# Last contraction block of a feed-forward product: 43 rows, or 128 rows filled with ones and zeros

## The chip, the core and the metric

The kernel runs on one core of one Trainium2 chip. The metric is the device time of one execution in microseconds (us). The core has TensorE (PE; its weight loads are listed apart as PEld), VectorE (DVE), ScalarE (ACT), GpSimd (POOL) and SyncE (SP), which issues the transfers. Each has its own instruction stream, and they meet at semaphores.

## The reference, cut to what matters

Five stages work on x of 4 x 512 x 256 fp32: a cross attention, a causal attention with a mixture of experts, a memory attention, a layer norm, and six local layers. The local layers matter here:

```python
FI = int(256 * 4 * 2 / 3)                                  # 682
def ffn_layer(x, g, bln, W1, b1, W2, b2):
    xn = (x - mu) / jnp.sqrt(var + 1e-05) * g + bln
    hg = xn @ W1 + b1
    a, gate = jnp.split(hg, 2, -1)                         # 682 each
    return a * jax.nn.gelu(gate, approximate=False) @ W2 + b2
for i in range(6):
    x = attn_layer(shift_tokens(x), Wqkv[i], ...) + x      # 16 heads of 64, window 64
    x = ffn_layer(shift_tokens(x), ...) + x
```

The second feed-forward product contracts over 682 values and adds the bias b2.

## The kernel before, in words

The 2048 rows of x are 16 tiles of 128 (`NT`); six layers make 96 tiles (`TILES`), worked in 48 pairs (`NP`). `local_layers` is one long block in which each engine runs its own list of steps, `pe_order`, `act_order`, `dve_order`, `pool_order` and `sp_order`. The lists come from `in_time`, which sorts the due times in the table `TIMES`, written by hand for one pair and repeated every 2000 units. Steps of several pairs are thus interleaved: while one pair is in its feed-forward layer, the next is in its attention.

The steps, for a pair: `xT` transposes x and splits it into a high and a low part (L1520, L1661, L1782); `chunk` multiplies it by Wqkv in three products (L1531 to L1533), after which ACT squares and copies (L1672, L1673), DVE and POOL apply the rotation (L1791, L1742, L1743, L1748) and the norm (L1798, L1800, L1751, L1805); `qk` transposes q and k (L1539, copied out by ACT at L1686 and L1688); `scores` (L1551, L1566), whose maximum and difference DVE takes (L1811, L1816); exp (L1691); `probT` (L1574, L1696); `values` (L1588, L1826, L1830); `oT` (L1596, L1701); `project` (L1604) adds the attention's result to x (L1835). Then the transfers `xs` shift x by one row (L1488 to L1491), DVE takes the mean and the variance (L1840, L1842, L1844) with a power on POOL (L1754), `xn` scales (L1847), `xnT` transposes (L1611), `ga` is the first feed-forward product (L1623 to L1625), with gelu on ACT (L1724, L1726) and the gated product on DVE (L1858), which writes `h`; and `ffn` is the second product (L1634), added to x at L1835 as well.

`h` is [128, 6, 256]: 682 values of a pair's 256 rows in `FC` = 6 blocks of 128 partitions. The last block holds `FR` = 42 of them in partitions 0 to 41; partition 42 stays at 1.0 and meets the bias b2 in the same partition of `w2`. So the sixth matmul of a tile reads 43 partitions and the five others read 128. In the trace each of these fp32 matmuls is two weight loads and two matmuls: ten of 128 rows and two of 43 rows for a tile. The first waits for `h_done`, and the last tells `f_full`. In the order of PE, the first `ffn` of a pair stands between two `qk` steps, the second between `oT` and a `chunk`.

PSUM banks go round in three rings: 0 to 3 for `xT`, `chunk`, `scores` and `ga`, 4 and 5 for transposes, 6 and 7 for outputs. A step waits until the earlier user of its bank has been read. The weights of the next layer come in pieces through the three slots of `stage` (L1442 to L1451) and are split by ACT and DVE (L1648, L1778) where the layer changes.

A first small block (L1337 to L1358) fills buffers: seven memsets on POOL, three on DVE, and a copy of the mask; after it all engines meet.

Of the kernel before, what the change touches and what calls it, by code (L numbers as in the profile page):

```python
# [14 lines left out]
P = 128  # L15
B, S, D = 4, 512, 256
# [9 lines left out]
FC = -(-FI // P)  # L26
FR = FI - (FC - 1) * P
# [6 lines left out]
def clear(nc, sems):  # L34

    nums = [s.num for s in sems]
    assert nums == list(range(nums[0], nums[0] + len(nums)))
    nc.gpsimd.sem_clear(range(nums[0], nums[0] + len(nums)))
    nc.all_engine_barrier()
# [1237 lines left out]
def local_layers(nc, mem, w):  # L1277

    with ExitStack() as ctx:
        def sb(name, shape, dt=F32):  # L1280
            return ctx.enter_context(nc.sbuf_tensor("l1_" + name, shape, dt))
# [8 lines left out]
        w2 = sb("w2", [P, FC, D])  # L1290
# [30 lines left out]
        h = sb("h", [P, FC, PAIR])  # L1321
# [14 lines left out]
        with nc.Block() as block:  # L1336
            @block.sync  # L1337
            def _(sp):
                sp.dma_start(mask, w["win_mask"].rearrange("k p q -> p k q")).then_inc(table, 16)

            @block.gpsimd
            def _(pool):
                nc.gpsimd.memset(v_odd[:], 1.0).then_inc(setup, 1)
                nc.gpsimd.memset(v_even[:], 1.0).then_inc(setup, 1)
                nc.gpsimd.memset(minus_half[:], -0.5).then_inc(setup, 1)
                nc.gpsimd.memset(zero[:], 0.0).then_inc(setup, 1)
                nc.gpsimd.memset(stage[:, 1:STAGES], 0.0).then_inc(setup, 1)
                nc.gpsimd.memset(xT_hi[:].bitcast(F32), 0.0).then_inc(setup, 1)
                nc.gpsimd.memset(xT_lo[:].bitcast(F32), 0.0).then_inc(setup, 1)

            @block.vector
            def _(dve):
                nc.vector.memset(h[32:64, FC - 1, :], 1.0).then_inc(setup, 1)
                nc.vector.memset(w1_hi[:].bitcast(F32), 0.0).then_inc(setup, 1)
                nc.vector.memset(w1_lo[:].bitcast(F32), 0.0).then_inc(setup, 1)
                dve.wait_ge(table, 16)
                nc.vector.tensor_copy(mask_bf[:], mask).then_inc(setup, 1)
                dve.wait_ge(setup, 11)  # L1358
        clear(nc, sems.all)

        pe_order = in_time(TIMES["PE"], {})
# [59 lines left out]
        def mixed(t):  # L1421

            return 16 * sum(1 if k % T == 0 else 2 for k in range(t + 1))
# [8 lines left out]
        with nc.Block() as block:  # L1432
# [61 lines left out]
            def _(pe):  # L1494
# [18 lines left out]
                for kind, n in pe_order:  # L1513
                    if kind == "xT":
                        if n >= NT // 2:
                            pe.wait_ge(xf_done, 2 * n + 2 - NT)
                        dst = big(kind, n)
                        for d in range(DC):
                            for k in range(2):
                                mm = nc.tensor.transpose(dst[:, d * PAIR + k * P:d * PAIR + (k + 1) * P], x[:, (2 * n + k) % NT, d * P:(d + 1) * P], ident[:])  # L1520
                        mm.then_inc(xt_full, 1)
                    elif kind == "chunk":
# [5 lines left out]
                        dst = big(kind, n)  # L1528
                        cut = slice(c * S, (c + 1) * S)
                        for d in range(DC):  # L1530
                            nc.tensor.matmul(dst, xT_tile(xT_hi, d, t), wq_hi[:, d, cut], start=(d == 0), stop=False)  # L1531
                            nc.tensor.matmul(dst, xT_tile(xT_hi, d, t), wq_lo[:, d, cut], start=False, stop=False)  # L1532
                            mm = nc.tensor.matmul(dst, xT_tile(xT_lo, d, t), wq_hi[:, d, cut], start=False, stop=(d == DC - 1))  # L1533
                        mm.then_inc(chunk_full, 1)
                    elif kind == "qk":
                        pe.wait_ge(qn_done, n // 2 + 1)
                        dst = transposed(kind, n)
                        for j in range(4):
                            mm = nc.tensor.transpose(dst[:, j * P:(j + 1) * P], qr[:, n % 4, j * P:(j + 1) * P], ident[:])  # L1539
                        mm.then_inc(qk_full, 1)  # L1540
                    elif kind == "scores":
# [11 lines left out]
                        for j in range(GROUP):  # L1553
                            c = GROUP * (n % 2) + j
                            for odd in range(2):
                                for k in range(2):
                                    half = odd ^ k
                                    r, q0 = slice(DH * k, DH * (k + 1)), half * WIN
                                    dst = both[k][q0:q0 + WIN, j * P:(j + 1) * P]
                                    keys = kT[r, c, (t % 2) * P + q0 - WIN:(t % 2) * P + q0 + WIN] if half == 1 or t % 2 == 1 else None  # L1560
                                    if keys is None and t % T == 0:
                                        dst, keys = dst[:, 0:WIN], kT[r, c, 0:WIN]
                                    elif keys is None:
                                        dst = dst.rearrange("p (a b) -> p a b", a=2)
                                        keys = kT[r, c, :].rearrange("p (a b) -> p a b", a=4)[:, 0:4:3, :]
                                    mm = nc.tensor.matmul(dst, qT[r, c, q0:q0 + WIN], keys, start=False, stop=(j == GROUP - 1 and odd == 1),  # L1566
                                                          skip_group_check=True)
                                    if j == GROUP - 1 and odd == 1:
                                        mm.then_inc(s_full, 1)
                    elif kind == "probT":  # L1570
                        pe.wait_ge(exp_done, n + 1)
                        dst = transposed(kind, n)
                        for j in range(4):
                            mm = nc.tensor.transpose(dst[:, j * P:(j + 1) * P], prob[:, n % PROBS, j * P:(j + 1) * P], ident[:])  # L1574
                        mm.then_inc(pt_full, 1)
                    elif kind == "values":


                        t = n // 3
                        pe.wait_ge(pt_read, 4 * t + (2 if n % 3 == 0 else 4))  # L1580
                        if n % 3 == 0:
                            pe.wait_ge(v_mixed, mixed(t))
                        dst = output(kind, n)
                        for s, head in enumerate(heads(n)):
                            g, j = 2 * (head // 8) + head % 2, head % 8 // 2
                            for half, v in ((0, v_even[:, head, 0:DH + 1]), (1, v_odd[:, t % 2, head, 0:DH + 1])):
                                q0 = j * P + half * WIN
                                mm = nc.tensor.matmul(dst[half * WIN:(half + 1) * WIN, s * (DH + 1):(s + 1) * (DH + 1)], probT[:, g, q0:q0 + WIN], v,  # L1588
                                                      start=True, stop=True, skip_group_check=True)
                        mm.then_inc(o_full, 1)  # L1590
                    elif kind == "oT":
                        pe.wait_ge(o_read, 3 * (n // 2) + (2 if n % 2 == 0 else 3))
                        dst = transposed(kind, n)
                        for j in range(4):
                            c = 4 * (n % 2) + j
                            mm = nc.tensor.transpose(dst[:, j * P:(j + 1) * P], o[:, c * P:(c + 1) * P], ident[:])  # L1596
                        mm.then_inc(ot_full, 1)
                    elif kind == "project":
                        if n % NT == 0:
                            pe.wait_ge(wo_in, 16 * (n // NT + 1))  # L1600
                        pe.wait_ge(ot_read, 2 * n + 2)
                        dst = output(kind, n)
                        for c in range(INNER // P):
                            mm = nc.tensor.matmul(dst[:, 0:D], oT[:, c * P:(c + 1) * P], wo[:, c, :], start=(c == 0), stop=(c == INNER // P - 1))  # L1604
                        mm.then_inc(p_full, 1)
                    elif kind == "xnT":
                        pe.wait_ge(xn_done, 2 * n + 2)
                        dst = transposed(kind, n)
                        for d in range(DC):
                            for k in range(2):  # L1610
                                mm = nc.tensor.transpose(dst[:, d * PAIR + k * P:d * PAIR + (k + 1) * P], xs[:, k, d * P:(d + 1) * P], ident[:])  # L1611
                        mm.then_inc(xnt_full, 1)
                    elif kind == "ga":
                        u, i = n // FC, n % FC
                        if i == 0:
                            pe.wait_ge(ylo_done, u + 1)
                        if n % (FC * NT // 2) == 0:
                            pe.wait_ge(w_done, len(PIECES) * (n // (FC * NT // 2) + 1))
                        dst = big(kind, n)
                        for k in range(2 if i < FC - 1 else 1):  # L1620
                            part = dst[:, k * PAIR:(k + 1) * PAIR]
                            for d in range(DC):
                                nc.tensor.matmul(part, w1_block(w1_hi, d, k, i), y_hi[:, d], start=(d == 0), stop=False)  # L1623
                                nc.tensor.matmul(part, w1_block(w1_hi, d, k, i), y_lo[:, d], start=False, stop=False)  # L1624
                                mm = nc.tensor.matmul(part, w1_block(w1_lo, d, k, i), y_hi[:, d], start=False, stop=(d == DC - 1))  # L1625
                        mm.then_inc(ga_full, 1)
                    elif kind == "ffn":
                        if n % NT == 0:
                            pe.wait_ge(w2_in, 48 * (n // NT + 1))
                        pe.wait_ge(h_done, FC * (n // 2 + 1))  # L1630
                        dst = output(kind, n)
                        for i in range(FC):
                            rows_in = P if i < FC - 1 else FR + 1
                            mm = nc.tensor.matmul(dst[:, 0:D], h[0:rows_in, i, (n % 2) * P:(n % 2 + 1) * P], w2[0:rows_in, i, :],  # L1634
                                                  start=(i == 0), stop=(i == FC - 1))
                        mm.then_inc(f_full, 1)

# [420 lines left out]
```

## Time and profile before

| | us |
|---|---|
| time, median of 3 runs | 4444.75 (4441.29 to 4451.57) |
| time of the profiled execution | 4448.08 |
| its span, first to last instruction | 4446.3 |
| local layers in it, about | 1506 to 4425 |
| mean granted TensorE clock | 0.931 |

The span is what the profile shows; the rest of the profiled execution's time, 1.8 us, lies around it. Durations below come from that execution.

### The profile page before, as it was taken

What the parts mean: (1) busy time and instruction counts of PE and PEld (TensorE: products, weight loads), DVE (VectorE), ACT (ScalarE), POOL (GpSimd) and SP (SyncE); (2) the same over time, 40 slices, a digit from 0 to 9 for tenths busy, and PEclk for the clock granted to TensorE, in tenths of its full rate; (3) what the DMA queues carried; (4) which work ended last, traced back from release to release, by engine and by line L of the source; (5) the groups of instructions that cost most, each with busy time, mean ns of one, the idle gap of its engine ahead of it and who ended that gap; (6) DMA issues with size and microseconds to landing.
All of it is one profiled execution on the core that took longest, in us unless ns stands there. A gap on an engine that the chain in (4) does not pass through costs nothing. (4 is left out here: it accounts for less than half of the span.)

```text
span 4446.3 us, 92076 instructions
## 1 busy us (share of the span) xinstructions
PE 3944.3 (89%) x35612; PEld 3179.4 (72%) x35612; DVE 2772.9 (62%) x5684; ACT 2141.5 (48%) x4327; POOL 1790.9 (40%) x1476
## 2 busy tenths in 40 slices
PE   5883888839995399999999999999999999999996
PEld 2652555538884278878888888888887888888885
DVE  2546666654445576677666676677667666766663
ACT  1331666612221255555555555565555555555552
POOL 0000000000001366666665566656656666565561
PEclk9886888859996599999999999999999999999998
DMA  2000000000000210021101110021002100111001
GB/s 84 1 0 11 2 2 2 1 31 28 19 1 11 67 41 21 23 56 40 30 23 30 53 42 23 23 64 39 23 23 55 52 22 23 48 49 29 23 19 52
DMA packets 101804, 131.43 MB, mean 30 GB/s; under 512 B 28540, under 2 KB 73886, under 8 KB 100766
## 3 DMA queue, kind: packets, MB, share of 16 engines
q1 hardware_dynamic: 100878, 121.79, 10.0%
q8 instruction: 266, 4.36, 0.4%
q10 hardware_dynamic: 528, 4.19, 0.2%
q14 instruction: 132, 1.08, 0.1%
HBM read 63.76 MB, written 4.19 MB: 15 GB/s over the span
## 5 line engine op out<-in xcount | busy, mean ns | idle before, releaser
L1751 POOL TENSOR_TENSOR l_norm<-l_norm,l_minus_half 128x16 f32<-128x16 f32 x192 | 603.7, 3144 | 41.3 <-DVE l_norm L1800 30.0
L1531 PE MATMUL psum<-l_wq_hi,l_xT_hi 128*128 128x512 f32 x1152 | 506.9, 440 | 15.1 <-DVE l_xT_lo L1782 13.4
L1748 POOL TENSOR_TENSOR l_qr<-l_qr,l_rot 128x512 f32<-128x512 f32 x384 | 498.1, 1302 | 44.2 <-DVE l_qr L1791 23.1
L1742 POOL TENSOR_TENSOR l_rot<-l_raw,l_turn 128x256 f32<-128x256 f32 x384 | 285.3, 743 | 551.4 <-ACT l_raw L1673 525.8
L1533 PE MATMUL psum<-l_wq_hi,l_xT_lo 128*128 128x512 f32 x1152 | 457.9, 398 | 0.0
L1532 PE MATMUL psum<-l_wq_lo,l_xT_hi 128*128 128x512 f32 x1152 | 456.8, 397 | 0.0
L1696 ACT COPY l_probT<-psum 128x512 f32<-128x512 f32 x384 | 220.6, 588 | 437.9 <-PE psum L1574 437.7
L1672 ACT ACTIVATE l_sq<-psum 128x512 f32<-128x512 f32 x384 | 229.3, 597 | 318.6 <-PE psum L1533 307.4
L94 POOL TENSOR_TENSOR rstd<-rstd,exponent 128x16 f32<-128x16 f32 x5 | 14.5, 2904 | 863.8 <-DVE rstd L82 463.5
L1604 PE MATMUL psum<-l_wo,l_oT 128*128 128x256 f32 x1536 | 347.2, 379 | 0.8 <-ACT l_oT L1701 0.8
L1623 PE MATMUL psum<-l_y_hi,l_w_hi 128*128 128x256 f32 x1056 | 316.9, 300 | 27.2 <-DVE l_h L1858 27.2
L1791 DVE TENSOR_TENSOR l_qr<-psum,l_turn 128x512 f32<-128x512 f32 x384 | 261.4, 681 | 116.7 <-ACT l_raw L1673 116.7
L1604 PEld LDWEIGHTS psum<-l_wo,l_oT 128*128 128x128 f32 x1536 | 291.2, 190 | 44.5 <-ACT l_oT L1701 1.0
L1754 POOL TENSOR_TENSOR l_mv<-l_mv,l_minus_half 128x1 f32<-128x1 f32 x96 | 97.4, 1014 | 502.8 <-DVE l_mv L1844 502.8
L1625 PE MATMUL psum<-l_y_hi,l_w_lo 128*128 128x256 f32 x1056 | 295.0, 279 | 0.0
L1624 PE MATMUL psum<-l_y_lo,l_w_hi 128*128 128x256 f32 x1056 | 294.7, 279 | 0.0
L1811 DVE TENSOR_REDUCE l_smax<-psum 128x4 f32<-128x512 f32 x384 | 245.2, 677 | 76.4 <-PE psum L1566 76.4
L1743 POOL TENSOR_TENSOR l_rot<-l_raw,l_turn 128x256 f32<-128x256 f32 x384 | 291.9, 760 | 0.0
L1634 PE MATMUL psum<-l_w,l_h 128*128 128x256 f32 (+1 forms) x1152 | 285.4, 390 | 1.1 <-DVE l_h L1858 1.1
L1805 DVE TENSOR_TENSOR l_qr<-l_qr,l_norm 128x1024 f32<-128x1024 f32 x192 | 277.2, 1444 | 8.9 <-POOL l_qr L1748 8.7
L1531 PEld LDWEIGHTS psum<-l_wq_hi,l_xT_hi 128*128 128x128 f32 x1152 | 219.1, 190 | 77.3 <-issue 31.3
L1840 DVE BATCH_NORM_STATS2 l_stats<-l_xs 128x6 f32<-128x256 f32 x96 | 41.0, 427 | 351.2 <-DMA l_xs<-x_all 218.4
(269 smaller groups left out, 9784.4 us busy)
## 6 DMA issues: line engine op xcount, KB each, us to landing
l_v_even<-l_v_odd SPq DMA_DIRECT2D x168, 264.0 KB, 3.7
l_stage<-L_ffn_Wqkv SPq DMA_DIRECT2D x72, 256.0 KB, 3.1
ex_w<-L_ffn_w SPq DMA_DIRECT2D x16, 512.0 KB, 5.3
l_wo<-L_ffn_Wo SPq DMA_DIRECT2D x6, 1024.0 KB, 5.5
l_xs<-x_all SPq DMA_DIRECT2D x96, 64.0 KB
l_xs<-x_all SPq DMA_DIRECT2D x96, 63.5 KB
xa_wkv<-L_xattn_Wkv ACTq DMA_DIRECT2D x1, 4096.0 KB
l_stage<-L_ffn_W SPq DMA_DIRECT2D x12, 341.0 KB, 4.3
```

The lines of the kernel that those rows point to most:

```text
L1531: nc.tensor.matmul(dst, xT_tile(xT_hi, d, t), wq_hi[:, d, cut], start=(d == 0), stop=False)
L1532: nc.tensor.matmul(dst, xT_tile(xT_hi, d, t), wq_lo[:, d, cut], start=False, stop=False)
L1533: mm = nc.tensor.matmul(dst, xT_tile(xT_lo, d, t), wq_hi[:, d, cut], start=False, stop=(d == DC - 1))
L1604: mm = nc.tensor.matmul(dst[:, 0:D], oT[:, c * P:(c + 1) * P], wo[:, c, :], start=(c == 0), stop=(c == INNER // P - 1))
L1623: nc.tensor.matmul(part, w1_block(w1_hi, d, k, i), y_hi[:, d], start=(d == 0), stop=False)
L1624: nc.tensor.matmul(part, w1_block(w1_hi, d, k, i), y_lo[:, d], start=False, stop=False)
L1625: mm = nc.tensor.matmul(part, w1_block(w1_lo, d, k, i), y_hi[:, d], start=False, stop=(d == DC - 1))
L1634: mm = nc.tensor.matmul(dst[:, 0:D], h[0:rows_in, i, (n % 2) * P:(n % 2 + 1) * P], w2[0:rows_in, i, :], start=(i == 0), stop=(i == FC - 1))
L1742: nc.gpsimd.tensor_tensor(r3[:, :, 0:HALF], q3[:, :, HALF:DH], sn[:, :, 0:HALF].to_broadcast([P, 8, HALF]), ALU.mult)
L1743: nc.gpsimd.tensor_tensor(r3[:, :, HALF:DH], q3[:, :, 0:HALF], sn[:, :, HALF:DH].to_broadcast([P, 8, HALF]), ALU.mult).then_inc(rot_done, 1)
L1748: nc.gpsimd.tensor_tensor(qr[:, n % 4], qr[:, n % 4], rot[:, n % 2], ALU.add).then_inc(add_done, 1)
L1751: nc.gpsimd.tensor_tensor(norm[:, n % 4], norm[:, n % 4], minus_half[:], ALU.pow).then_inc(pow_done, 1)
```

## The change

The sixth matmul of each tile reads all 128 partitions of `h` and `w2`, like the five others. For that the whole last block of `h` is set to ones instead of partitions 32 to 63, and the last block of `w2` is set to zeros once, ahead of all loads of weights; the loads write partitions 0 to 42 of it as before. The rows 43 to 127 multiply ones by zeros. One memset and one semaphore count are added.

```diff
             @block.vector
             def _(dve):
-                nc.vector.memset(h[32:64, FC - 1, :], 1.0).then_inc(setup, 1)
+                nc.vector.memset(h[:, FC - 1, :], 1.0).then_inc(setup, 1)
+                nc.vector.memset(w2[:, FC - 1, :], 0.0).then_inc(setup, 1)
                 nc.vector.memset(w1_hi[:].bitcast(F32), 0.0).then_inc(setup, 1)
...
-                dve.wait_ge(setup, 11)
+                dve.wait_ge(setup, 12)
...
                         for i in range(FC):
-                            rows_in = P if i < FC - 1 else FR + 1
-                            mm = nc.tensor.matmul(dst[:, 0:D], h[0:rows_in, i, (n % 2) * P:(n % 2 + 1) * P], w2[0:rows_in, i, :],
+                            mm = nc.tensor.matmul(dst[:, 0:D], h[:, i, (n % 2) * P:(n % 2 + 1) * P], w2[:, i, :],
                                                   start=(i == 0), stop=(i == FC - 1))
                         mm.then_inc(f_full, 1)
```

## Rows read from the trace of the kernel before

**Rows 1.** The page: busy time of each engine and its share of the span.

```profile
PE 3944.3 (89%) x35612; PEld 3179.4 (72%) x35612; DVE 2772.9 (62%) x5684; ACT 2141.5 (48%) x4327; POOL 1790.9 (40%) x1476
```

**Rows 2.** Stages: us, busy us of each engine (x instructions), PEclk, DMA, GB/s.

```profile
1700.00:4400.00 2700.00, 2651.12 (x25133) 2206.56 (x25133) 1837.86 (x3236) 1536.29 (x2833) 1625.98 (x1343) 1.00 0.13 35
...
1980.00:1992.00 12.00, 9.25 (x104) 7.57 (x108) 10.28 (x20) 9.65 (x20) 3.53 (x4) 0.86 0.57 154
```

**Rows 3.** Waits, 1700 to 4400: us in total, times, longest.

```profile
ACT l_probT L1696 <- PE psum L1574: 417.0, 206, 5.0
...
PE psum L1623 <- DVE l_h L1858: 26.7, 46, 1.1
...
PE psum L1574 <- ACT l_qT L1686: 10.1, 5, 2.5
```

**Rows 4.** Groups by shape, weight loads: xcount | busy us, mean ns | idle before.

```profile
L1634 PEld LDWEIGHTS psum<-l_w,l_h 128*128 128x128 f32 x960 | 176.4, 192 | 22.0 <-DVE l_h L1858 1.3 <-issue 0.3
L1634 PEld LDWEIGHTS psum<-l_w,l_h 43*128 43x128 f32 x192 | 28.2, 184 | 32.1 <-issue 32.1
```

**Rows 5.** Timeline of a second `ffn`: start us, us, instruction, xcount [idle before].

```profile
3004.02 2.95 PE L1634 MATMUL psum<-l_w,l_h 128*128 128x256 f32 x12
...
3006.27 0.29 PEld L1634 LDWEIGHTS psum<-l_w,l_h 43*128 43x128 f32 x2 [0.33 <-issue]
3006.90 0.19 PEld L1531 LDWEIGHTS psum<-l_wq_hi,l_xT_hi 128*128 128x128 f32 x1 [0.33 <-issue]
...
3007.23 0.40 PE L1532 MATMUL psum<-l_wq_lo,l_xT_hi 128*128 128x512 f32 x1
```

**Rows 6.** Timeline of the same `ffn` in narrow windows of PE.

```profile
3005.53 0.81 PE L1634 MATMUL psum<-l_w,l_h 128*128 128x256 f32 x3
...
3005.96 0.79 PE L1634 MATMUL psum<-l_w,l_h 128*128 128x256 f32 x2
3006.27 0.70 PE L1634 MATMUL psum<-l_w,l_h 43*128 43x256 f32 x2
```

**Rows 7.** Timeline of PE at the `project` that follows.

```profile
3008.40 3.62 PE L1604 MATMUL psum<-l_wo,l_oT 128*128 128x256 f32 x16
3011.66 0.58 PE L1531 MATMUL psum<-l_wq_hi,l_xT_hi 128*128 128x512 f32 x1
3012.09 0.39 PE L1532 MATMUL psum<-l_wq_lo,l_xT_hi 128*128 128x512 f32 x1
```

**Rows 8.** Timeline of PE at a first `ffn`.

```profile
3046.72 0.49 PE L1539 MATMUL psum<-ident,l_qr 128*128 128x128 f32 x3
3047.05 2.95 PE L1634 MATMUL psum<-l_w,l_h 128*128 128x256 f32 x12
...
3050.34 0.48 PE L1531 MATMUL psum<-l_wq_hi,l_xT_hi 128*128 128x512 f32 x1
```

**Rows 9.** Timeline from `scores` to the fourth `ga`.

```profile
3014.75 1.29 DVE L1811 TENSOR_REDUCE l_smax<-psum 128x4 f32<-128x512 f32 x2 [1.56 <-PE psum L1566]
...
3017.16 0.41 DVE L1835 TENSOR_TENSOR x_all<-x_all,psum 128x256 f32<-128x256 f32 x1
...
3023.42 0.43 DVE L1840 BATCH_NORM_STATS2 l_stats<-l_xs 128x6 f32<-128x256 f32 x1 [5.85 <-DMA l_xs<-l_zero]
...
3025.85 0.38 PE L1623 MATMUL psum<-l_y_hi,l_w_hi 128*128 128x256 f32 x1 [0.87 <-DVE l_h L1858]
```

**Rows 10.** Timeline where the layer changes.

```profile
1980.39 0.62 ACT L1648 CAST l_wq_hi<-l_stage 128x512 fp32r<-128x512 f32 x1 [2.33 <-DMA l_stage<-L_ffn_Wqkv]
...
1981.63 1.08 PE L1574 MATMUL psum<-ident,l_prob 128*128 128x128 f32 x4 [2.50 <-ACT l_qT L1686]
```

**Rows 11.** Timeline of the first small block.

```profile
1506.15 0.27 DVE L1353 MEMSET l_h<- 32x256 f32 x1 [0.92 <-PEq L39]
1507.07 2.40 DVE L1354 MEMSET l_w_hi<- 128x2816 f32 x1 [0.65 <-issue]
...
1512.33 0.30 DVE L1357 CAST l_mask_bf<-l_stage 128x384 bf16<-128x384 f32 x1
```

## The prediction

> **What bounds the kernel now.** The page comes first. TensorE is busy for 89% of the span, VectorE for 62%, ScalarE for 48%, GpSimd for 40% [rows 1]. That is an average over unlike stages, so the table of stages is next: from 1700 to 4400 us, which is most of the local layers and holds nearly all the changed matmuls, TensorE has work in flight for 2651 of 2700 us at a granted clock of 1.00, that is 2.4 GHz [rows 2]. Busy matmuls overlap, so a high figure alone does not prove a bound. The table of waits does: others wait for TensorE (ScalarE 417 us for the transposes of L1574 alone), while TensorE's longest entry is 26.7 us, and it is one and the same wait of about 0.55 us in each pair, for the product `h` at L1858, to get a bank for a later `ga` [rows 3]. So over this stretch the time is the sum of the steps from one matmul to the next in TensorE's list, plus a few small waits. What counts for a matmul is therefore not its 0.38 to 0.48 us in the trace but the distance from its start to the next start.
>
> **What a tile pays for the 43 rows.** Among the groups of weight loads, the 960 of 128 rows in this product have 22.0 us of idle time before them, and the 192 of 43 rows have 32.1 us, which no semaphore explains ("issue") [rows 4]. Two loads belong to a tile and only the first can pay for a change of shape, so that is 32.1 / 96 = 0.33 us each. The timeline of one tile shows it: 0.33 us before the first 43-row load, and again 0.33 us before the load that follows, which is a 128-row load of another product [rows 5]. Between equal shapes the next load runs under the present matmul; where the number of rows changes it waits for that matmul to get through.
>
> The distances give the price. In the narrow windows three full matmuls start from 3005.53 and the third of them at 3005.96: 0.43 for two steps, 0.215 each. From there the first 43-row matmul starts at 3006.27, a step of 0.31 [rows 6]. The whole second `ffn` goes from 3004.02 to the start of L1532 at 3007.23: 3.21 us for twelve steps and one 512-column step [rows 5]. The `project` just behind it is the same thing without a change of shape: sixteen fp32 matmuls of the same 128 x 256 form, followed by the same `chunk`, 3008.40 to 3012.09, 3.69 us [rows 7]. Four steps fewer make 3.69 - 4 x 0.215 = 2.83. The change gives back 3.21 - 2.83 = **0.38 us** at each second `ffn`.
>
> The first `ffn` of a pair is followed by four transposes and then a `chunk`: 3047.05 to 3050.34, 3.29 us. A transpose step is (3047.05 - 3046.72) / 3 = 0.11 [rows 8]. The step from the last fp32 instruction into the chunk's first record is short: the sixteenth matmul of `project` starts at 3008.40 + 15 x 0.215 = 3011.63, and L1531 at 3011.66, 0.03 [rows 7]. With 128 rows all through, 12 x 0.215 + 3 x 0.11 + 0.03 = 2.94. It gives back 3.29 - 2.94 = 0.35; the rounding of two decimals leaves 0.34 to 0.35, and I take **0.34**.
>
> 48 x (0.38 + 0.34) = **34.6 us** less in TensorE's list. The last tiles, which run in the tail, have the same two shape changes around them.
>
> On the skill's side, the Trainium skill, TensorEngine Tiling (Array Packing), section Key Properties, says that changing the tiling mode drains the engine; this trace agrees in kind, with 0.33 us at either change. The same skill's TensorE: Matmul & The Clock Gate, section LDWEIGHTS, says that a load is priced by its columns and not by its rows; by that alone the sum would be nothing, and the trace agrees only for the load itself (184 against 192 ns [rows 4]), not for the gaps around it.
>
> **What of it reaches the end.** Time taken out of TensorE's list counts unless the list meets a wait that did not depend on it. The standing wait of each pair is the one at the fourth `ga`. Its chain is in the trace: `scores` ends on TensorE and VectorE starts on it at 3014.75, adds the projection at 3017.16, the shifted copy of x goes through transfers, for which VectorE waits 5.85 us, to 3023.42, then come statistics, norm and product, and TensorE goes on at 3025.85 [rows 9]. Both `ffn` steps lie outside it: one at 3004 ahead of these `scores`, one at 3047 behind. So the chain moves forward as a whole, with its 0.87 us of wait (0.55 in most pairs) unchanged. Nothing is lost there.
>
> Where the layer changes it is otherwise. ScalarE sits idle 2.33 us for a piece of the next weights, the copy of q behind it in its list comes late, and TensorE waits 2.50 us for it [rows 10]; this happens 5 times, 10.1 us in all [rows 3]. The first `ffn` of the pair ends some microseconds ahead of that wait, so what it gives back only makes the wait longer: 5 x 0.34 = 1.7 us lost. In that window the granted clock averages 0.86, so part of it ran at 1.2 GHz [rows 2]; an idle time of 2.8 instead of 2.5 us may shift when that begins. A mean of 0.86 over 12 us costs 12 x 0.14 = 1.7 us against the full clock. Over five layer changes that is up to 8 us which could move either way; I put nothing for it and keep 5 us of it in the range.
>
> **What it adds.** One memset of 128 x 256 on VectorE, and a memset of `h` over 128 partitions instead of 32. VectorE is the one that ends the small block, with the mask copy at 1512.33. The trace has no memset of 128 x 256 there; the nearest, 32 x 256, took 0.27 us, with 0.65 us idle up to the next one [rows 11]. The bounds are 0.2 us, if the idle time belongs to the block's start and a new memset falls into it, and 0.27 + 0.65 = 0.9 us, if each instruction there brings its own. The rows at hand show one memset with such a gap and none without, so I take **0.9**. The 43-row matmul as such is no cheaper: its own step is bound by its 256 columns, and no extra step arises from reading 128 rows, as the ten others show with 0.215. The loads of `w2` and their transfers are untouched.
>
> **The sum.** -34.6 + 1.7 + 0.9 = -32.0 us. The profiled execution took 4448.1 us (span 4446.3 and 1.8 around it), so it would be 4416.1; it lies 3.3 us above the median of the runs. Against the median: 4444.75 - 32.0 = **4412.7**, 0.7% less.
>
> **Rivals.**
> - *Absorbed by half.* Some wait that is now just covered opens when TensorE comes earlier, behind one of the two steps. The candidate is ScalarE's or VectorE's copy of a transposed tile, since these engines work through lists of their own; at the first `ffn` the transposes follow at once. Against it: over 2700 us hardly a TensorE wait is listed besides the one of rows 3, and these engines wait for TensorE, not the reverse. All of the first kind lost: 48 x 0.34 = 16.3, time 4444.75 - 32.0 + 16.3 - 1.7 = 4427. Chance 0.06.
> - *Nothing.* The gap belongs to the end of the product and not to the rows (the last block's operands are written last, or `f_full` is told there). Then the 0.33 us stay and only the memset is left: 4445.6. Against it: `project` tells its semaphore in the same way and has a step of 0.03 behind it [rows 7], and the first gap lies in the middle of a tile. Chance 0.04. The Trainium skill's rule on weight loads cited above, taken for the whole step, would come to the same time.
> - *Slower.* The shifted copy of x is the longest link of a pair's chain, 5.85 us [rows 9], issued by SyncE, which issues the loads of weights and the copies of v in the same list. If the earlier start puts it behind another transfer in each pair, its wait grows; the 0.87 us at the fourth `ga` is no cover, it grows with it. It decides from 32.0 / 48 = 0.67 us per pair on; at 1 us per pair the time is 4444.75 + 48 - 32 = 4461. For it speaks only that transfers vary; against it, that SyncE's orders shift with the rest of the pair. Chance 0.03.
>
> **The numbers.** The forecast has 0.87. Its own range goes from 4444.75 - 34.6 = 4410, less 5 for the clock at layer changes and 2 for the spread of runs, 4403, up to 4424, where a quarter of the 34.6 is absorbed and runs spread by 3. The rivals hold 0.13, so the range 4403 to 4424 may leave them out. What a measurement of this kernel can tell from no change is about 0.2%, 9 us, so below 4436 is faster: forecast and the absorbed case, 0.93; no change 0.04; slower 0.03.
>
> **What would show it.** In the changed kernel's profile there is one group at L1634, 128 rows x 1152, without idle time by "issue" before its loads; from the first start of an `ffn` to the L1532 behind it 2.83 us; a pair of tiles shorter by 0.72 us; the wait at L1623 still near 27 us; the wait at L1574 for L1686 up from 10.1 towards 12 us; the mask copy of the small block later by up to 0.9 us. If the wait at L1623 or a new one grows to 10 us or more, the absorption is real. If a gap of 0.33 stands in the middle of a tile, the reason was not the rows.

## The result, and the profile after

The changed kernel takes 4411.99 us (median of 6 runs, 4410.37 to 4415.06); the kernel before, in 6 runs, takes 4445.09 us. The ratio is 0.9923, 95% interval [0.9912, 0.9934]. Forecast were 4412.7 us. The profiled execution took 4411.69 us, its span 4409.9; before they were 4448.08 and 4446.3.

The line numbers of TensorE's instructions are one higher after the change, up to L1634, which stays. On the page of the changed kernel the busy time of TensorE is 39.5 us less than in [rows 1], and its share of the span is 89% as before, since the gaps between matmuls were counted as busy in the records of the matmuls ahead. The other engines stay where they were:

```profile
PE 3904.8 (89%) x35612; PEld 3189.8 (72%) x35612; DVE 2771.8 (63%) x5685; ACT 2141.4 (49%) x4327; POOL 1791.7 (41%) x1476
```

The groups by shape show it. There is one group of loads at L1634 instead of two, and none of its idle time is "issue"; before, 192 loads of 43 rows had 32.1 us of it [rows 4]:

```profile
L1634 PEld LDWEIGHTS psum<-l_w,l_h 128*128 128x128 f32 x1152 | 212.6, 191 | 26.6 <-DVE l_h L1858 1.3
```

The timeline of TensorE at the first and at the second `ffn` of one pair after the change:

```profile
2970.33 2.76 PE L1634 MATMUL psum<-l_w,l_h 128*128 128x256 f32 x12
...
2973.28 0.47 PE L1532 MATMUL psum<-l_wq_hi,l_xT_hi 128*128 128x512 f32 x1
...
2986.17 2.76 PE L1634 MATMUL psum<-l_w,l_h 128*128 128x256 f32 x12
2988.57 0.58 PE L1532 MATMUL psum<-l_wq_hi,l_xT_hi 128*128 128x512 f32 x1
2988.99 0.39 PE L1533 MATMUL psum<-l_wq_lo,l_xT_hi 128*128 128x512 f32 x1
```

From the first `ffn` to the chunk behind the transposes it is 2973.28 - 2970.33 = 2.95 us, where it was 3.29 [rows 8]; from the second to the second record of the chunk 2988.99 - 2986.17 = 2.82, where it was 3.21 [rows 5]. That is 0.34 and 0.39 us, 0.73 a pair.

The starts of two first `ffn` steps in succession give the period of a pair. After the change:

```profile
3028.76 2.76 PE L1634 MATMUL psum<-l_w,l_h 128*128 128x256 f32 x12
...
3086.93 2.76 PE L1634 MATMUL psum<-l_w,l_h 128*128 128x256 f32 x12
```

Before, the one behind that of [rows 8]:

```profile
3105.94 2.95 PE L1634 MATMUL psum<-l_w,l_h 128*128 128x256 f32 x12
```

3105.94 - 3047.05 = 58.89 us before and 3086.93 - 3028.76 = 58.17 after. Taken over the 47 periods of the trace, the usual one is 58.89 before and 58.14 after, 0.75 us less; only the five where the layer changes (61.5 to 64 us), some beside them and the last ones differ much.

The standing wait of a pair keeps its chain and its length. The timeline from `scores` to the fourth `ga`, after the change, in a pair whose wait is the longer one as in [rows 9]:

```profile
2996.51 1.29 DVE L1811 TENSOR_REDUCE l_smax<-psum 128x4 f32<-128x512 f32 x2 [1.57 <-PE psum L1567]
...
2998.92 0.41 DVE L1835 TENSOR_TENSOR x_all<-x_all,psum 128x256 f32<-128x256 f32 x1
3005.18 0.43 DVE L1840 BATCH_NORM_STATS2 l_stats<-l_xs 128x6 f32<-128x256 f32 x1 [5.85 <-DMA l_xs<-l_zero]
...
3007.08 0.48 DVE L1858 SCALAR_TENSOR_TENSOR l_h<-psum,l_cols,l_gate 128x256 f32<-128x256 f32 x1
...
3007.61 0.38 PE L1624 MATMUL psum<-l_y_hi,l_w_hi 128*128 128x256 f32 x1 [0.87 <-DVE l_h L1858]
```

5.85 and 0.87 us are the same two numbers as before. This is the longer case; in most pairs of both kernels VectorE waits 5.5 us for the transfer. The waits of TensorE from 1700 to 4364 us have no new entry of weight beside those of [rows 3]; four of their rows are:

```profile
PE psum L1624 <- DVE l_h L1858: 25.9, 46, 1.1
PE psum L1575 <- ACT l_qT L1686: 12.6, 5, 3.0
PE psum L1589 <- ACT l_probT L1696: 2.7, 4, 0.8
PE psum L1540 <- ACT l_probT L1696: 2.4, 2, 1.7
```

The small block after the change shows what the added memset costs:

```profile
1503.61 0.27 DVE L1353 MEMSET l_h<- 128x256 f32 x1 [0.93 <-PEq L39]
1503.88 0.27 DVE L1354 MEMSET l_w<- 128x256 f32 x1
1504.69 2.40 DVE L1355 MEMSET l_w_hi<- 128x2816 f32 x1 [0.53 <-issue]
...
1509.95 0.30 DVE L1358 CAST l_mask_bf<-l_stage 128x384 bf16<-128x384 f32 x1
```

From the first memset to the mask copy it is 6.34 us; before it was 6.18 [rows 11]. The memset over 128 partitions takes 0.27 us like that over 32, the second follows at once, and the gap before the next shrinks from 0.65 to 0.53. The memsets cost 0.16 us.

The local layers start at another moment in each execution (1513.8 before, 1511.4 after, between 1504 and 1513 in the experiments), with nothing changed ahead of them but the memsets, 0.16 us. So the clean figure of a profile is the time from the first transpose of the local layers (L1520 or L1521) to the end of the span. Before it is 4446.3 - 1513.8 = 2932.5 us, after it 4409.9 - 1511.4 = 2898.5: 34.0 less. I call it the length of the last stage below. The other 2.4 us between the two spans lie ahead of it and, but for the 0.16 us of the memsets, have nothing to do with the change.

### The profile page after: what moved, and what is told of

The parts are those of the page before. It is cut to its first block and busy times, and to the rows that moved or that the text cites. A ratio compares the mean times of both kernels' runs of the same rounds, so it can differ in the third digit from the quotient of the medians.

```text
span 4409.9 us, 92077 instructions
## 1 busy us (share of the span) xinstructions
PE 3904.8 (89%) x35612; PEld 3189.8 (72%) x35612; DVE 2771.8 (63%) x5685; ACT 2141.4 (49%) x4327; POOL 1791.7 (41%) x1476
## 3 DMA queue, kind: packets, MB, share of 16 engines
q1 hardware_dynamic: 100878, 121.79, 10.1%
## 5 line engine op out<-in xcount | busy, mean ns | idle before, releaser
L1634 PE MATMUL psum<-l_w,l_h 128*128 128x256 f32 x1152 | 265.9, 381 | 1.1 <-DVE l_h L1858 1.1
```

## The experiments

e1 to e4 and e6 ask what the two gaps of a tile belong to, e5 what the memsets do, e7 what the standing wait is. The kernels of a group ran on one chip with the kernel before.

**e1 and e2: 64 or 65 rows.** The changed kernel, with the last block read over fewer partitions. e1 has 64; e2 has 65 in that place:

```diff
+                            rows_in = P if i < FC - 1 else 64
-                            mm = nc.tensor.matmul(dst[:, 0:D], h[:, i, ...], w2[:, i, :],
+                            mm = nc.tensor.matmul(dst[:, 0:D], h[0:rows_in, i, ...], w2[0:rows_in, i, :],
```

> The changed kernel with the last block read over 64 partitions instead of 128 (ones times zeros fill it as before). Shape theory: 64 rows are still a smaller shape than the 128 of the neighbours, so both gaps of 0.33 us return and the time is that of the kernel before plus the small memset, 4445 to 4447 us. Rival, the odd number 43 is what costs (a count that fills no 32-row strip): 64 is a full shape, the gaps stay away, 4412 us.

> The changed kernel with the last block read over 65 partitions instead of 128. If the gap belongs to the shape that the array is set to, and 65 rows need the full one, there is no gap and the time is 4412 us. Rival, any change in the number of rows between neighbours costs the gap: 4445 to 4447 us.

e1: 4444.74 us, ratio to before 1.0 [0.9991, 1.001]; last stage 2930.3 us. e2: 4416.02 us (4408.29 to 4417.51), ratio 0.9933 [0.9916, 0.995]; last stage 2898.3 us, as the changed kernel's. The groups of loads, first of e1 and then of e2:

```profile
L1635 PEld LDWEIGHTS psum<-l_w,l_h 64*128 64x128 f32 x192 | 28.3, 184 | 31.8 <-issue 31.8
```

```profile
L1635 PEld LDWEIGHTS psum<-l_w,l_h 65*128 65x128 f32 x192 | 36.7, 191 | 5.0
```

One row decides. With 64 rows there are 31.8 us of unexplained idle time, 0.33 per tile, and a load of 184 ns; with 65 rows the trace lists none (5.0 us before 192 loads is 0.03 each, and the full loads beside them have as much), and the load takes the 191 ns of a full one, though its neighbours have 128 rows. So neither the odd number nor a difference in rows as such costs the gap. 43 and 64 rows behave as one shape, 65 and 128 as another, and the gap stands where one follows the other. Fewer than 43 rows were not run. That the array is set to another shape in between is the reading that fits; the traces show the rows and the waits, not the setting. Of the 85 padded rows the gain needs 22.

**e3: the short block first.** The kernel before, with the blocks of a tile in the order 5, 0, 1, 2, 3, 4:

```diff
-                        for i in range(FC):
+                        for k, i in enumerate([FC - 1] + list(range(FC - 1))):
...
-                                                  start=(i == 0), stop=(i == FC - 1))
+                                                  start=(k == 0), stop=(k == FC - 1))
```

> The kernel before with the 43-row block taken first instead of last in each tile. Shape theory: a tile still has two changes of shape, one going in from the transposes ahead, one into the first full block, and the sum of the steps is the same, 4445 us within 6. Rival, the gaps belong to the end of the product, where the semaphore is told and the last operands have just been written: the gap in the middle of the tile vanishes with the last block full, and the time falls by 0.2 to 0.4 us a tile, 4407 to 4426 us.

4449.36 us, ratio 1.0008 [0.9998, 1.0017]; last stage 2932.6 us, against 2932.5 before. The timeline of the weight loads at one tile of e3:

```profile
3002.39 0.29 PEld L1634 LDWEIGHTS psum<-l_w,l_h 43*128 43x128 f32 x2 [0.17 <-issue]
3003.01 2.02 PEld L1634 LDWEIGHTS psum<-l_w,l_h 128*128 128x128 f32 x10 [0.33 <-issue]
3005.06 0.19 PEld L1531 LDWEIGHTS psum<-l_wq_hi,l_xT_hi 128*128 128x128 f32 x1
```

The gap has left the end of the tile and stands behind the short block. The one ahead of it is 0.17 and not 0.33 us, where the matmul ahead is now a transpose of 128 columns; the tile as a whole costs the same. The timelines of TensorE at four transposes and the block behind them, in e3 and then in the changed kernel, say why:

```profile
3001.86 0.60 PE L1596 MATMUL psum<-ident,l_o 128*128 128x128 f32 x4
3002.39 0.70 PE L1634 MATMUL psum<-l_w,l_h 43*128 43x256 f32 x2
```

```profile
2969.89 0.60 PE L1540 MATMUL psum<-ident,l_qr 128*128 128x128 f32 x4
2970.33 0.38 PE L1634 MATMUL psum<-l_w,l_h 128*128 128x256 f32 x1
```

From the first transpose to the block it is 0.53 us into a short one and 0.44 into a full one. The 0.09 us between them are also what the step into the short block costs at the end of a tile, 0.31 - 0.215, where the gap is 0.33. The length of the gap is not the price. The rival that tied the gaps to the end of the product falls.

**e4 and e6: one short block more, or another one.** e4 is the kernel before with a second short block, e6 the changed kernel with one short block in the middle. Both leave out 64 products of the contraction:

```diff
-                            rows_in = P if i < FC - 1 else FR + 1
+                            rows_in = FR + 1 if i == FC - 1 else 64 if i == 2 else P
```

```diff
+                            rows_in = 64 if i == 2 else P
```

> The kernel before with a second short block: the third block of each tile is read over 64 of its 128 partitions (64 products of the contraction are left out), apart from the last one of 43. It doubles the suspected cost. Shape theory: two more changes of shape per tile. In the middle of the product each costs the gap of 0.31 - 0.215 = 0.09 us and the exposed load, 0.32 - 0.215 = 0.105 us, so 0.39 us a tile, 96 x 0.39 = 37.6 us less about 1 us absorbed at layer changes: 4481 us, between 4476 and 4486. Rival, nothing but the last block matters: 4445 us or less.

> The changed kernel with its third block read over 64 partitions (64 products of the contraction are left out), the last block full. One short block as in the kernel before, elsewhere in the tile. Shape theory: two changes of shape return, 96 x 0.39 = 37.6 us less about 1 us at layer changes, 4412 + 37 = 4449 us, 4444 to 4453. Rival, the cost was tied to the last block: 4412 us.

e4: 4483.15 us, ratio 1.0087 [1.0068, 1.0107]; last stage 4476.9 - 1507.8 = 2969.1 us, 36.6 longer than before. e6: 4448.9 us, ratio 1.0007 [0.9997, 1.0017]; last stage 2936.7, 38.2 longer than after. The timeline of the loads of one tile in e4 has four gaps:

```profile
3016.63 0.73 PEld L1634 LDWEIGHTS psum<-l_w,l_h 128*128 128x128 f32 x4
3017.69 0.29 PEld L1634 LDWEIGHTS psum<-l_w,l_h 64*128 64x128 f32 x2 [0.33 <-issue]
3018.32 0.73 PEld L1634 LDWEIGHTS psum<-l_w,l_h 128*128 128x128 f32 x4 [0.33 <-issue]
3019.38 0.29 PEld L1634 LDWEIGHTS psum<-l_w,l_h 43*128 43x128 f32 x2 [0.33 <-issue]
3020.01 0.19 PEld L1531 LDWEIGHTS psum<-l_wq_hi,l_xT_hi 128*128 128x128 f32 x1 [0.33 <-issue]
```

A short block in the middle of a tile costs 0.38 to 0.40 us (36.6 / 96 and 38.2 / 96); at the end of it 34.0 / 96 = 0.35 (the timelines above showed 0.34 and 0.39). Two short blocks cost the sum: e4's stage is 70.6 us longer than the changed kernel's. The block of 64 rows does half the multiplications and is the dearer one.

**e5: the memsets alone.** The changed kernel with the 43-row matmul put back:

```diff
+                            rows_in = P if i < FC - 1 else FR + 1
-                            mm = nc.tensor.matmul(dst[:, 0:D], h[:, i, ...], w2[:, i, :],
+                            mm = nc.tensor.matmul(dst[:, 0:D], h[0:rows_in, i, ...], w2[0:rows_in, i, :],
```

> The changed kernel with its two memsets, and the 43-row matmul put back. By the bounds of the prediction the small block is longer by 0.2 to 0.9 us and the rest as before: 4445 to 4446 us, no difference that can be measured. If the memsets (which also fill partitions that nobody read) were part of the gain, the time would lie clearly below 4440.

4446.48 us, ratio 1.0001 [0.9992, 1.0011]. The filling costs nothing that can be measured and gives nothing. Its last stage is 4439.4 - 1508.8 = 2930.6 us, 1.9 less than before for the same steps, e1's is 2.2 less: so much do two profiled executions differ.

**e7: the standing wait.** The changed kernel with one due time of VectorE changed, so that the product of a pair's first `ga` block stands ahead of the statistics:

```diff
     "DVE": {
...
-        "ga": [4829, 4912, 5020, 5153, 5183, 5318],
+        "ga": [4810, 4912, 5020, 5153, 5183, 5318],
```

> The changed kernel with one due time of VectorE moved: the product of the first ga block of a pair (due 4829) at 4810, ahead of the statistics that wait 5.85 us for the shifted copy of x. It tests whether the wait of 0.55 us at L1624 in each pair is a wait behind those statistics. If it is, the 26 us of that wait go, since TensorE's list is the bound everywhere else: 4412 - 25 = 4387 us, and at least 4395 where the next bank (0.65 us behind) takes a part. Rival, the chain through the shifted copy holds the pair in another way (the transposes of the scaled rows wait for it): the wait moves there and the time stays at 4412.

4385.25 us (4380.81 to 4390.08), ratio to the kernel before 0.9868 [0.9852, 0.9885]; last stage 4379.0 - 1504.6 = 2874.4 us, 24.1 less than the changed kernel's. It beats both kernels. The timeline of VectorE at that place, and then the waits of TensorE from 1700 to 4340 us:

```profile
2978.97 0.41 DVE L1835 TENSOR_TENSOR x_all<-x_all,psum 128x256 f32<-128x256 f32 x1
2981.54 0.48 DVE L1858 SCALAR_TENSOR_TENSOR l_h<-psum,l_cols,l_gate 128x256 f32<-128x256 f32 x1 [2.16 <-ACT l_gate L1724]
2985.21 0.43 DVE L1840 BATCH_NORM_STATS2 l_stats<-l_xs 128x6 f32<-128x256 f32 x1 [3.19 <-DMA l_xs<-l_zero]
```

```profile
PE psum L1575 <- ACT l_qT L1686: 13.1, 5, 2.9
...
PE psum L1624 <- DVE l_h L1858: 0.6, 2, 0.3
```

The product starts 2.57 us behind the sum of x, inside the time in which VectorE had waited for the transfer, and the statistics start as early as they did (6.24 us behind that sum, against 6.26 in the changed kernel). TensorE's wait goes from 25.9 to 0.6 us, and the stage is shorter by nearly all of it.

## Why the prediction was right

**The bound.** "The time is the sum of the steps from one matmul to the next in TensorE's list" was right. Three kernels show it. e4 puts 37.6 us into the list by the expectation and the stage grows by 36.6; e2 takes out what the changed kernel does and the stage is as short as its own, 2898.3 us; e7 takes out a wait of 25.3 us and the stage shrinks by 24.1.

**The price.** Forecast: 0.34 and 0.38 us per `ffn`, 34.6 us in all. Measured in the timeline: 0.34 and 0.39. The steady period fell by 0.75 us a pair; 0.73 of it are these two. That the reason is the number of rows read (43 or 64 against 65 or 128) and not the block, its place or its contents is shown by e1 to e6. Two readings of the prediction were too simple. It let the load wait "where the number of rows changes"; e2 changes it from 128 to 65 and pays nothing. And it called the 43-row matmul's own step bound by its 256 columns; that step is 0.32 us and not 0.215 (the last section has the row). The forecast took whole distances between starts, which hold that excess, and so did not suffer.

**The chain at the fourth `ga`.** It moved forward as a whole, as said, with 25.9 us of wait instead of 26.7. e7 adds what the prediction left unsaid: the wait of 5.85 us (5.5 in most pairs) for the transfer did not hold the pair at all, except through the place of one product in VectorE's list.

**The layer changes.** Forecast: 1.7 us lost there, with the wait at L1574 rising from 10.1 towards 12 us. It stands at 12.6. But e5 and e1, which have the gaps, show 12.2 and 12.0 us there:

```profile
PE psum L1575 <- ACT l_qT L1687: 12.2, 5, 2.6
```

```profile
PE psum L1575 <- ACT l_qT L1687: 12.0, 5, 2.8
```

So the rise between two profiles proves nothing. All nine say more: in the six kernels with short blocks that wait is 10.1, 12.0, 12.1, 10.4, 12.2 and 10.9 us (before, e1, e3, e4, e5, e6), in the three without it is 12.6, 13.8 and 13.1 (after, e2, e7). The means are 11.3 and 13.2, 1.9 us apart. The steady pairs alone would have given 48 x 0.75 = 36 us and the stage gave 34.0, so about 2 us stayed behind. Both fit the forecast in direction and size. With one profile of each kernel and 2 us between profiles of the same steps they support it and do not prove it, and no run isolates it. The clock, for which the prediction kept 5 us in its range, is a second cause that was not separated: over stretches of 12 to 15 us around the five layer changes the mean granted clock is 0.86 to 0.89 at four and 1.00 at one before, and 0.86 to 0.89 at three and 1.00 at two after.

**The memset.** This term was mis-sized: 0.9 us forecast, 0.16 measured. The lower bound of 0.2 was the right one: a second short memset has no gap of its own, and the gap of 0.65 us belongs to what comes behind both. With it right, the forecast would have been 4412.0, which no measurement tells apart from 4412.7.

**How close.** The forecast lies 0.7 us from the measured median, and that closeness is luck. The last stage became 34.0 us shorter where 34.6 - 1.7 = 32.9 were forecast, the memsets cost less than forecast, and profiles of the same steps differ by 2 us. What the runs bear out is a gain of 34 us within about 2.

**The rivals.** Absorption by half, 4427 us, lies outside all runs. "Nothing" is refuted by e3 and e6, and by the result. The slower case needed the transfer of the shifted copy to grow; the wait for it stayed at 5.85 us, and at 5.5 in most pairs.

## What to carry to other kernels

In a dense list of matmuls, price each by the distance to the next start and look for idle time of the weight loads that no semaphore explains. A block of 43 or 64 rows among full ones cost 0.34 to 0.40 us here for its two changes of shape; filled with zeros up to 65 rows or more it is free work in the place of a stall, as long as TensorE's list is the bound. And where an engine waits on a transfer in the middle of its list, look for a step behind it whose operands are there already: here moving one such step gave 24 us, where the padding gave 34.

## What the runs showed of the hardware that was not expected

The limit between the shapes lies between 64 and 65 rows (31.8 us of unexplained idle time in 192 loads against none). The gap's length goes with the matmul ahead: 0.33 us behind an fp32 matmul of 256 columns, 0.17 behind a transpose of 128 columns (e3). And the change of shape costs more than the gap. In the kernel before, the second short matmul of the tile in [rows 6] is this row of a narrow window:

```profile
3006.59 0.38 PE L1634 MATMUL psum<-l_w,l_h 43*128 43x256 f32 x1
```

It starts 0.32 us behind the first, at 3006.27, though both have the same shape; equal full ones are 0.215 apart. The 0.31 us of the step into the short block and these 0.32 make 0.20 us more than two full steps. The way out costs the same again: in e4 the full block behind the 64-row one starts 0.31 us after the last short matmul, at 3018.32, and its second matmul 0.32 us after that. The start of the last stage moved by up to 9 us between profiled executions of kernels that are the same up to there; the length of the stage, for the same steps, agreed within 2.2 us.
